# Centred head sums, table loads placed early, and an earlier flag count in a one-core transformer-like kernel

**Trace summary.** One profiled execution on the slowest core, in us unless ns is written; L12 is line 12 of the kernel. 1 busy time (PEld: TensorE's weight loads), 2 busy tenths in 40 slices (PEclk: granted clock), 3 DMA queues, 4 the chain that ended last, 5 costly groups with the idle time before them and its releaser, 6 DMA issues.

```text
span 867.3 us, 35362 instructions
## 1 busy us (share of the span) xinstructions
PE 792.7 (91%) x15912; PEld 545.6 (63%) x15912; DVE 484.7 (56%) x828; ACT 493.0 (57%) x555; POOL 89.3 (10%) x78
## 2 busy tenths in 40 slices
PE   6899999999999999999999999987987799859967
PEld 3457587787776776776877877854432354546555
DVE  4875745545446446355455465415899743554573
ACT  1266677777777777777777777762510322242532
POOL 2000000000000000000000000000177230000000
PEclk9999999999999999999999999998999999979979
DMA  7374344643543544435436436300400000000001
GB/s 223 105 269 131 111 124 140 184 135 108 178 127 122 161 130 137 138 116 168 117 111 189 127 102 189 102 3 3 74 0 0 1 1 0 1 0 1 1 0 49
DMA packets 62047, 84.11 MB, mean 97 GB/s; under 512 B 6992, under 2 KB 57680, under 8 KB 61520
## 3 DMA queue, kind: packets, MB, share of 16 engines
q1 hardware_dynamic: 61904, 81.89, 30.7%
HBM read 26.78 MB, written 1.05 MB: 32 GB/s over the span
## 4 chain that ended last, share of the span: by engine, by line
PE 77%; DVE 14%; POOL 4%; issue 4%; ACT 1%; DMA 1%; DVEq 0%; POOLq 0%; SPq 0%; ACTq 0%
PE PS L453 18%; PE PS L375 12%; PE PS L365 11%; PE PS L489 11%; PE PS L245 3%; PE PS L693 3%; PE PS L253 2%; POOL AT L736 2%; POOL arena L736 2%; PE PS L426 2%; PE PS L232 2%; PE PS L976 2%; PE PS L970 2%; PE PS L972 2%; PE PS L403 1%
## 5 line engine op out<-in xcount | busy, mean ns | idle before, releaser
L529 ACT ACTIVATE arena<-PS 128x1024 f32<-128x1024 f32 (+1 forms) x416 | 402.5, 1021 | 152.7 <-PE PS L489 152.4
L453 PE MATMUL PS<-arena 128*32 128x128 f32 x6656 | 229.2, 273 | 3.7 <-issue 3.5
L453 PEld LDWEIGHTS PS<-arena 128*32 128x32 f32 x6656 | 188.4, 110 | 47.8 <-issue 39.6
L416 DVE COPY arena<-PS 128x512 f32<-128x512 f32 (+1 forms) x128 | 74.0, 589 | 163.7 <-PE PS L375 163.7
L489 PE MATMUL PS<-arena 64*128 64x128 f16 (+1 forms) x3328 | 131.5, 218 | 3.7 <-ACT arena L529 2.0
L489 PEld LDWEIGHTS PS<-arena 64*128 64x128 f16 (+1 forms) x3328 | 94.1, 95 | 47.4 <-issue 25.5
L365 PE MATMUL PS<-arena,WA 96*32 96x512 f32 (+1 forms) x1024 | 108.5, 520 | 10.0 <-DMA arena<-ctx_t 7.5
L375 PE MATMUL PS<-WA,arena 96*32 96x128 f32 (+1 forms) x3264 | 114.3, 276 | 2.3 <-DVE k_parts L387 0.5
L375 PEld LDWEIGHTS PS<-WA,arena 96*32 96x32 f32 (+1 forms) x3264 | 84.0, 109 | 15.7 <-DVE k_parts L387 5.0
L433 POOL TENSOR_TENSOR arena<-arena,WA 128x512 f16<-128x512 f32 x32 | 33.3, 1041 | 514.3 <-PE PS L453 486.2
L385 DVE TENSOR_SCALAR arena<-PS,WA 128x512 f16<-128x512 f32 x64 | 40.5, 633 | 39.5 <-PE PS L365 39.5
(11 more groups left out here) (192 smaller groups left out, 725.1 us busy)
## 6 DMA issues: line engine op xcount, KB each, us to landing
arena<-ctx_t SPq DMA_DIRECT2D x32, 600.4 KB, 5.0
arena<-arena SPq DMA_DIRECT2D x140, 128.0 KB, 2.5
arena<-k_parts SPq DMA_DIRECT2D x128, 128.0 KB, 3.4
arena<-arena SPq DMA_DIRECT2D x64, 144.2 KB, 2.2
arena<-k_parts SPq DMA_DIRECT2D x64, 144.2 KB, 2.6
WB<-w_b SPq DMA_DIRECT2D x1, 3402.5 KB, 13.4
X<-x_t SPq DMA_DIRECT2D x1, 1024.0 KB, 8.5
X<-x_q SPq DMA_DIRECT2D x1, 1024.0 KB, 7.3
```

Of the source, the lines that this page charges most:

```text
L416: return V.tensor_copy(v_sb[u][0:rows, 4 * g:4 * g + n, :, 0:16], ps[0:rows, bank, 0:n * P].rearrange("p (n h m) -> p n h m", n=n, h=PAIRS))
L453: mm = PE.matmul(ps[32 * c:32 * c + 32, 4 + u, r * P:(r + 1) * P], v_sb[u][0:rows, i, h, :], p_sb[buf][0:rows, h * P:(h + 1) * P], start=( ...
L529: A.activation(p_sb[P_RING[NB * u + i]][0:rows, :].rearrange("p (a n) -> p a n", a=2), ps[0:rows, 2 * par:2 * par + 2, :], ACT.Exp, scale= ...
```

**Timings so far.**

| | before |
|---|---|
| median of 3 runs | 866.59 us (864.19 to 869.35) |
| the profiled execution's own time | 869.11 us |
| span of the profiled execution | 867.3 us |
| TensorE busy | 792.7 us (91%) |
| VectorE busy | 484.7 us (56%) |
| ScalarE busy | 493.0 us (57%) |
| GpSimd busy | 89.3 us (10%) |

**Reference program.**

```python
x = x + xattn(_layernorm(x), ctx_768)           # ends with  @ Wo + bo
x = x + attn(_layernorm(x), ...)                # GLA + feed-forward
x = x + ffn(_layernorm(x), ...)                 # router, slots, cell
# inside the GLA, 16 heads of 8 channels:
S = a_t[..., None] * S + k_t[..., :, None] * v_t[..., None, :]
o_t = jnp.einsum('bhk,bhkv->bhv', q_t, S)
mu = jnp.mean(o, axis=-1, keepdims=True)
var = jnp.mean((o - mu) ** 2, axis=-1, keepdims=True)
o = (o - mu) / jnp.sqrt(var + LN_EPS)           # over the 8 channels of a head
out = o * _silu(xb @ wog.T + bog) @ wo.T
# inside the router and the cell:
h = jax.nn.gelu(ctx @ w1 + b1, approximate=False)
route_logits = (h @ w2 + b2) / (jnp.abs(tau) + 0.1)
r = jax.nn.sigmoid(i_r + h_r); z = jax.nn.sigmoid(i_z + h_z)
n = jnp.tanh(i_n + r * h_n)
```

**Patch.** The matrix `head_sum` has the mean over the head subtracted, so that what accumulates in banks 4 to 7 is the centred head output. The copy to slot 6, the centring product and VectorE's copy of its result are gone for "normo"; ScalarE squares from PSUM, VectorE multiplies the gate from PSUM, and the means go to bank 0. The count of the flag stands between the second and the third chunk of the projection. Two one-column activations load the gelu and the sigmoid tables ahead of the waits for their inputs.

```diff
-            "normo": (slot(6), slot(9), slot(7), slot(11), "head_"),
+            "normo": (None, slot(9), None, slot(11), "head_"),
...
+        def stat_bank(kind):
+
+            return 0 if kind else 4
+
         def norm_pe(pe, tag, src_ready, between=None, ahead=None):
             src, dst, centred, square, kind = NORMS[tag]
-            for c in range(NC):
+            for c in range(NC if src is not None else 0):
                 src_ready(c)
...
-                mm = mean_of(square, c, kind, 4)
+                mm = mean_of(square, c, kind, stat_bank(kind))
...
             for c in range(NC):
-                act.wait_ge(s["norm_centred"], base(tag) + c + 1)
+                if src is None:
+                    act.wait_ge(s["osum_ps"], gla_count(D - 1, c))
+                    A.activation(chunk(square, c), ps[:, 4 + c, :], ACT.Square).then_inc(s["norm_squared"], 1)
+                    continue
+                act.wait_ge(s["norm_centred"], centre_base(tag) + c + 1)
...
-            A.activation(stat[0][:, 0:n], ps[:, 4, 0:n], ACT.Sqrt, bias=eps[:, 0:1]).then_inc(s["norm_root"], 1)
+            A.activation(stat[0][:, 0:n], ps[:, stat_bank(kind), 0:n], ACT.Sqrt, bias=eps[:, 0:1]).then_inc(s["norm_root"], 1)
...
-            for c in range(NC):
-                dve.wait_ge(s["norm_mean"], base(tag) + c + 1)
+            for c in range(NC if src is not None else 0):
+                dve.wait_ge(s["norm_mean"], centre_base(tag) + c + 1)
...
-            gemm(pe, w("x_wo"), AT, 0, "xo_ps")
-            pe.wait_ge(s["worst"], 1)
-            PE.matmul(ps[0:1, 7, 0:1], okay_min, w("ones")[:, 0:1], start=True, stop=True).then_inc(s["count_ps"], 1)
+            for c in range(NC):
+                if c == 2:
+                    pe.wait_ge(s["worst"], 1)
+                    PE.matmul(ps[0:1, 7, 0:1], okay_min, w("ones")[:, 0:1], start=True, stop=True)\
+                        .then_inc(s["count_ps"], 1)
+                PE.matmul(ps[:, c, :], w("x_wo"), chunk(AT, c), start=True, stop=True).then_inc(s["xo_ps"], 1)
...
-            norm_pe(pe, "normo", lambda c: pe.wait_ge(s["o"], c + 1))
+            norm_pe(pe, "normo", None)
...
-            for c in range(NC):
-                act.wait_ge(s["osum_ps"], gla_count(D - 1, c))
-                A.copy(chunk(slot(6), c), ps[:, 4 + c, :]).then_inc(s["o"], 1)
             norm_act(act, "normo")
...
             norm_act(act, "norm3")
+            A.activation(roots[:, 6:7], eps[:, 0:1], ACT.Gelu)
             act.wait_ge(s["hb"], 1)
...
+            A.activation(roots[:, 5:6], eps[:, 0:1], ACT.Sigmoid)
             act.wait_ge(s["gh"], 1)
...
-                    dve.wait_ge(s["norm_centred"], base("normo") + c + 1)
-                    V.tensor_tensor(chunk(slot(10), c), chunk(slot(7), c), chunk(slot(8), c), ALU.mult)\
+                    dve.wait_ge(s["norm_squared"], base("normo") + c + 1)
+                    V.tensor_tensor(chunk(slot(10), c), ps[:, 4 + c, :], chunk(slot(8), c), ALU.mult)\
...
         head_sum[np.arange(P), v, head * D + v] = 1
+    head_sum -= same[:, None, :] * np.float32(1.0 / D)
```

More of the change, by code:

```diff
@@ L223, in base, with centre_base @@
             return NC * ORDER.index(tag)
+        def centre_base(tag):
+            return NC * [t for t in ORDER if NORMS[t][0] is not None].index(tag)
         def stat_rows(kind):
```

**Estimate beforehand.** The prediction took the kernel as a chain hopping between engines, chunk by chunk, where a step counts only if the next engine waits. 866.6 - 4.2 (head normalisation) - 0.6 (flag) - 0 (tables) = 861.8 us, range 859.0 to 864.6.

**Effect.** Faster: a run takes 0.87% less time than it did.

| | before | after |
|---|---|---|
| median of 13 runs each, taken side by side | 869.35 us | 862.54 us |
| lowest to highest | 864.19 to 872.07 us | 856.52 to 865.67 us |
| ratio after to before | | 0.9913, 95% interval 0.989 to 0.9935 |
| span of the profiled execution | 867.3 us | 860.8 us |

By the ratio the change saves 7.6 us of 869.35 us, with an interval of 5.7 to 9.6 us; the means of the 13 runs are 7.7 us apart, the medians 6.8 us. Single runs of either kernel lie up to 9 us apart, so one trace shows where time went and only the many runs show how much.

What follows compares the result with a forecast made beforehand.

Steps and rivals of the forecast that it cites:

- the flag: At TensorE's branch by the projection: count two chunks earlier, yet TensorE reaches the branch only some 0.6 us earlier; gain 0.6 us.
- the head normalisation: Head sums leave TensorE centred, so the last square starts 4.2 us earlier and everything behind moves with it; gain 4.2 us.
- The failed step: In the flag term: TensorE finishes the projection before reaching its branch, so only some 0.6 us come free.
- a slightly shorter pause hardly changes that: Behind TensorE's branch: first products took 5.88 us, against 3.4 for such a group elsewhere, and stay nearly so.
- The table loads: At the logit and gate products: the loads that move, 1.28 us each, are hidden already; gain 0.
- The rival named in the forecast: Normalisation: TensorE pauses longer, its clock falls, some 2.5 us per product group lost two or three times; near 868 us.

**Why the prediction was right, and where one step was wrong.**

The forecast was 861.8 us, a gain of 4.8 us. Measured were 862.54 us against 869.35 us; by the ratio of all runs 7.6 us less, between 5.7 and 9.6 us. The direction held and the time lay in the range, but that the time came within 0.7 us is in part luck. The sum started from 866.6 us, the median of three runs of the kernel before; 13 runs have 869.35 us, 2.8 us more. And the gain was forecast 2.8 us too small. The two errors cancel. The gain was larger than forecast because one of its terms, the flag, was sized too small.

The main cause is the shorter chain of the head normalisation. ScalarE squares the centred head sums straight from PSUM, where before there stood a copy, a centring product and a second copy. From the start of the last head sums to the spreading products the trace has 5.22 us instead of 9.41 us: 4.19 us, against a forecast of 4.2 us. The reasoning of this term held. The last square moved to the place of the copy, everything behind it moved with it, and the gate products, which had kept VectorE busy up to the reciprocal, now end 0.92 us before the reciprocal starts. With the head sums changed alone the kernel took 863.10 us against 868.56 us, 5.7 us less (3.4 to 8.1).

The second cause is the earlier flag. With only the count moved between the second and the third chunk of the projection the kernel took 863.68 us against 868.56 us, 4.4 us less (2.5 to 6.4), where the forecast had 0.6 us. The failed step reads: "It still finishes the projection first, so it reaches the branch only some 0.6 us earlier." That TensorE's own branch sets its restart was right: with TensorE's wait for the flag, its load and its branch left out, it restarted 0.05 us after VectorE's first addition. But the restart follows the flag and not the end of the projection. With the count at the end, TensorE restarted 4.49 and 4.42 us after the flag was written. With the count between the chunks it was 4.05 to 4.74 us in five traces, although the projection still had about 1.7 us of products to run at that point. So the way from the flag through the branch ran while products already issued were still running. The start of the projection and the restart stand 6.3 to 6.6 us apart in three of the five, instead of 8.4 to 8.5 us: some 2 us from the move. The other two had 7.00 us, with a restart 4.74 us after the flag, and 7.94 us, where the first half of the projection itself ran at a lower clock.

The other half of the flag's gain is clock, which the forecast put at nothing with "a slightly shorter pause hardly changes that"; the pause went from 4.68 us to 2.33 us in the kernel with the flag alone. Behind a pause of 4.6 to 4.7 us the eight products took 5.88 and 5.40 us. Behind the shorter pauses, 2.3 to 3.0 us with the branch in place and less without it, they took 3.70 us in five of six traces. 5.88 less 3.70 is 2.18 us, and with the earlier restart of 2.15 us this gives the 4.4 us measured. The sixth is the trace of the change itself, with 5.40 us, which is why that pair of traces alone shows only 0.48 us of it. The timed executions bear the size out: with the flag alone the mean granted clock over the span was 0.9880 in 10 executions, against 0.9853 in 17 of the kernel before, and 0.0027 of 865 us is an estimated 2.3 us. That it is the shorter pause that keeps the clock is likely by these counts, but no run changed the pause alone.

The table loads were forecast at nothing and brought nothing: from the spreading products of the third normalisation to the logits the traces have 7.27 and 7.28 us, and the last sigmoid starts 0.03 us behind the end of the last gate product before and 0.04 us after. The load was already hidden behind products that TensorE ran in any case. The Trainium skill (ScalarE: Activation LUTs, What ACT_TABLE_LOAD costs) gives about 1283 ns for a load, and the traces agree with 1.28 us.

The rival named in the forecast, a clock that falls in the normalisation because TensorE has less to do, did occur, but not always. It cost 1.69 us in the first trace of the change (5.41 us for the spreading products, the first behind the normalisation's reciprocal, against 3.72 us) and in the one without TensorE's branch. It did not occur in a second trace of the very same program, nor with the head sums alone. In the normalisation it was thus a loss of part of the executions, once and not two or three times over. The reason that the forecast gave for it, a longer pause, is not what the traces show: the pause ahead of these products is 2.35 us before and after. What is gone is work ahead of it, the 3.60 us of centring products; with them the clock was full in both traces, without them in two of four. With the pause filled by two extra products it was full in both, and in all ten executions of that kernel the clock over the span was 0.988 or 0.990, where 11 of 20 without the filling had 0.984 or 0.986. The Trainium skill (TensorE: Matmul & The Clock Gate, What's actually happening) says that the array runs at 2.4 GHz when busy and at 1.2 GHz after idling, and that the number of slow products differs between runs of one kernel. The traces agree: a mean granted clock of 0.68 in one execution and 1.00 in the other, over the same products.

The traces of one pair do not close the sum by themselves. They are 6.5 us apart, and 2.0 us of that is the cross attention, which nothing in the change touches. Over the eight traces of this study its end lies between 580.8 and 584.8 us. What the change did in that pair is 2.07 + 0.48 + 4.19 - 1.69 = 5.05 us; with full clock in both places it is 2.07 + 2.18 + 4.19 = 8.4 us. The measured 7.6 us lies between the two, as it should if part of the executions lose clock. It is also less than 10.1 us, the sum of the 4.4 and 5.7 us that the two parts gained when changed alone. The intervals are wide enough for that, but the clock says the same: the part of the gain that the mean granted clock accounts for is an estimated 2.3 and 1.5 us for the two alone and 0.7 us for the whole change on the chip where it was timed a second time. The shorter waits add up, 2.15 and 4.19 us; the gains in clock do not.

What stays open: how much filling the pause gains in time (it keeps the clock higher, and side by side on one chip the medians were 859.41 and 861.77 us, but the interval of the difference reaches from -0.2 to 4.6 us), why the head sums alone raise the clock at all, and why TensorE needs over 4 us from the flag to its first product where VectorE needs 1.3 us. A shorter branch body was not tried. The Trainium skill (Advanced Engine Details and Errata, Control Flow Timing) gives about 108 ns for a compare-and-branch. No run here isolates that instruction; the whole way from the flag to TensorE's next product was 4.05 to 4.74 us.

**What to carry to other kernels.**

Where engines take turns on four chunks, a linear step (centring) folded into the weights of an earlier product removes not the time of one product but the whole round through the engines, here 4.2 us. A value on which TensorE branches should be produced as early as its inputs allow, even in the middle of products that are still to run: here the wait started at the value, not behind the products. A pause that shortens can pay twice, here 2.15 us of wait and 2.18 us of clock, since the products behind it may keep their clock; look at how long the same products take in several traces before putting a number on it.

**What the hardware showed that was not expected.**

- TensorE's way from a flag written by VectorE through its branch to the next product took 4.05 to 4.74 us in seven traces with the branch, VectorE's own to its first addition 1.3 us, and ScalarE's start of its next instruction 0.7 us.
- The granted clock behind the same 2.35 us pause of the same program was 0.68 in one execution and 1.00 in another. Also the projection, behind a pause of 1.58 us, took 3.6 us instead of 1.95 us for its first half in two of the six traces in which the count follows that half, with a granted clock of 0.55 over that stretch in one of them.
- Copies and squares of 128x512 from PSUM cost ScalarE nearly the same, 0.58 to 0.60 us, so squaring in place of the copy was free.
